# A shorter batch pipeline and another order of early expert tiles in a fused AdaLN, attention and mixture-of-experts kernel

### What does this kernel compute?

```python
mod = (_silu(L0_c) @ L0_wmod).reshape(L0_c.shape[0], 6, 1, -1)
sa, ca, ga, sb, cb, gb = (mod[:, 0], mod[:, 1], mod[:, 2], mod[:, 3], mod[:, 4], mod[:, 5])
...
h = _layernorm(x, axis=-1) * (1 + ca) + sa
x = x + ga * _L0_attn_ref(h, L0_attn_wq, L0_attn_bq, L0_attn_wk, L0_attn_bk, L0_attn_wv, L0_attn_bv, L0_attn_wo, L0_attn_bo)
h = _layernorm(x, axis=-1) * (1 + cb) + sb
x = x + gb * _L0_ffn_ref(h, L0_ffn_gate, L0_ffn_experts_w1, L0_ffn_experts_w2, L0_ffn_experts_w3)
```

```python
scores = jnp.where(band, scores, -jnp.inf)
probs = jax.nn.softmax(scores, axis=-1)
...
routing_weights, selected = jax.lax.top_k(router_logits, TOP_K)
routing_weights = jax.nn.softmax(routing_weights, axis=-1)
...
hid = jax.nn.silu(g) * u
eo = jnp.einsum('ebsi,eih->ebsh', hid, experts_w2)
out = jnp.einsum('ebsh,bse->bsh', eo, tok_w)
```

### What does the change do?

Pipeline steps, turns of psM, the last step, list two, and the lead of the row loads.

- The steps of the pipeline run to `B - 1`; step `B` is written out after the loop for each engine.
- A batch's `attn_T` shares its turn of `psM` with `h2_T` of the batch before (left and right half, at j == 6), and `project_out` shares one with `logits` (j == 7 of the same step). `rank_rows` shares one with `project_v`. `project_out` was at j == 1 of the next step, `logits` at j == 6.
- `put_rows(b)` of the loop goes from step b + 5 to step b + 4 (its last part at the start of b + 5).
- The rest of batches 5 to 7 and list two are given to other expert tiles.
- Rows are loaded 4 tiles ahead instead of 7; the ring has 7 places as before.

SyncE:

```diff
+    XLEAD = 4
...
-            for n in range(XRING):
+            for n in range(XLEAD):
                 load_xs(n)
-            copy_h2(B - 2)
+            copy_h2(B - 3)
             for n in range(NTILE):
                 if n + TRING < NTILE:
                     if n + TRING == NEARLY:
                         sp.wait_ge(s["list_ready"], 4)
                     load_w1(n + TRING)
-                if n + XRING < NTILE:
-                    if n + XRING == NEARLY:
+                if n + XLEAD < NTILE:
+                    if n + XLEAD == NEARLY:
                         sp.wait_ge(s["list_ready"], 4)
                         sp.wait_ge(s["blanked"], 32)
                         for done, count in xs_put_by(B):
                             sp.wait_ge(done, count)
-                    load_xs(n + XRING)
+                    load_xs(n + XLEAD)
                 if n == 2:
+                    copy_h2(B - 2)
+                if n == 6:
                     copy_h2(B - 1)
```

TensorE, the loop and what follows it:

```diff
-            for step in range(-AHEAD, B + 1):
+            for step in range(-AHEAD, B):
...
-                    if j == 1 and has(step - 3):
-                        project_out(step - 3, step - 5 if step >= 5 else None)
-                    if j == 7 and has(step - 2) and step < B:
-                        attn_T(step - 2)
-                    if j == 6 and step < B and has(step - 4):
-                        logits(step - 4)
-                    if j == 7 and has(step - 3) and step < B:
-                        h2_T(step - 3)
+                    if j == 6 and has(step - 2):
+                        attn_and_h2_T(step - 2, step - 3)
...
+                    if j == 7 and has(step - 2):
+                        project_out_and_logits(step - 2, step - 3)
...
             pe.wait_ge(s["list_ready"], 2)
+            attn_and_h2_T(B - 2, B - 3)
             xs_T(0, "xsT_first")
+            for i in range(4, 8):
+                weigh_values(B - 1, i)
             pe.wait_ge(s["xsT_ready"], 1)
             xs_T(1)
+            project_out_and_logits(B - 2, B - 3)
             up(0, 0)
```

GpSimd, what follows the loop, and the tiles:

```diff
+            put_rows(EB - 2, 1, 1)
+            mask_probs(B - 1, 0)
+            ln2_rstd(B - 3)
+            pad_term(B - 2)
+            mask_probs(B - 1, 2)
+            put_rows(EB - 1, 0, 0)
+            put_rows(EB - 1, 0, 1)
+            mask_probs(B - 1, 4)
+            put_rows(EB - 1, 1, 0)
+            put_rows(EB - 1, 1, 1)
+            mask_probs(B - 1, 6)
...
             for n in range(NTILE):
+                scatter(n)
+                if n == 1:
+                    put_rows(B - 3, 0, 0)
+                    put_rows(B - 3, 0, 1)
...
+                if n == 7:
                     put_rows(B - 1, 0, 0)
-                if n == 7:
+                    put_rows(B - 1, 0, 1)
                     put_rows(B - 1, 1, 0)
-                scatter(n)
...
                     put_rows(B - 1, 1, 1)
```

VectorE, the end of the list in the tiles:

```diff
-                if n == 5:
+                if n == 8:
+                    read_ranks(B - 1)
                     place_rows(B - 1)
-                if n == 6:
                     late_tiles()
-                if n == 7:
+                if n == 9:
                     late_list()
```

More of the change, by code:

```diff
@@ L365, in _ @@
                     copy_h2(step - 3)
-                if step >= B - 1:
-                    load_w2(step - (B - 1))
+            load_w2(0)
+            load_w2(1)
             sp.wait_ge(s["list_ready"], 2)
@@ L505, in h2T_copy @@
                     act.wait_ge(s["lg_ps"], b)
-                nc.scalar.copy(h2T[:], late(b)[:, 0:L]).then_inc(s["h2T_ready"], 1)
+                nc.scalar.copy(h2T[:], late(b)[:, L:2 * L]).then_inc(s["h2T_ready"], 1)
             def weights_exp(b):
@@ L511, in weights_exp @@
                 nc.scalar.activation(wts[:, 1, tt], wts[:, 0, tt], ACT.Exp).then_inc(s["wt_exp"], 1)
-            for step in range(-AHEAD, B + 1):
+            for step in range(-AHEAD, B):
                 has = lambda b: 0 <= b < B
                 for j in range(NPAIR):
[L516 to L521, removed]
+                    if j == 3 and has(step - 4):
+                        weights_exp(step - 4)
                     if j == 0 and has(step + AHEAD):
@@ L541, in _ @@
                         m_copy(step, 0)
-                    if j == 7 and has(step - 2) and step < B:
+                    if j == 7 and has(step - 3):
+                        h2T_copy(step - 3)
+                    if j == 7 and has(step - 2):
                         aT_copy(step - 2)
@@ L547, in _ @@
                         o_copy(step - 2)
+            for j in range(NPAIR):
+                if j == 1:
+                    m_copy(B - 1, 1)
+                if j == 4:
+                    weights_exp(EB - 1)
+                exps(B - 1, j)
+                if j == 3:
+                    o_copy(B - 2)
             def silu(m, r):
@@ L576, in _ @@
             w3_copy(0, 0)
+            h2T_copy(B - 3)
+            aT_copy(B - 2)
             w3_copy(1, 1)
             xsT_copy(0, 0)
+            o_copy(B - 1)
             xsT_copy(1, 1)
@@ L739, in _ @@
             nc.gpsimd.tensor_scalar(part_tile[:, 1], iota_e[0:1], -float(CAP // P), -0.5 - 0.5 / P, ALU.mult, ALU.add).then_inc(s["route_const"], 1)
-            for step in range(-AHEAD, B + 1):
+            for step in range(-AHEAD, B):
                 has = lambda b: 0 <= b < B
                 for j in range(NPAIR):
-                    if 5 <= step < B and j >= 4:
-                        put_rows(step - 5, (j - 4) // 2, j % 2)
-                    if j == (3 if step < B else 2) and has(step - 3):
+                    if j == 0 and has(step - 5):
+                        put_rows(step - 5, 1, 1)
+                    if j == 0 and has(step - 3):
+                        x1_sum(step - 3)
+                    if j % 2 == 1 and j != 5 and has(step - 1):
+                        mask_probs(step - 1, j - 1)
+                    if j == 2 and has(step + AHEAD + 1) and step + AHEAD + 1 >= 2:
+                        ln1_rstd(step + AHEAD + 1)
+                    if j == 2 and has(step - 3):
@@ L747, in _ @@
                         ln2_rstd(step - 3)
-                    if j == 3 and step == B:
+                    if j == 4 and has(step - 2):
                         pad_term(step - 2)
-                    if j == 1 and has(step - 3) and step < B:
-                        x1_sum(step - 3)
-                    if j % 2 == 1 and has(step - 1):
-                        mask_probs(step - 1, j - 1)
-                    if step == B and 2 <= j <= 5:
-                        put_rows(3, (j - 2) // 2, j % 2)
@@ L756, in _ @@
[L756 to L765, removed]
+                    if j == 4 and has(step - 3):
+                        h2_scale(step - 3)
@@ L766, in _ @@
+                    if j == 5 and has(step - 3):
+                        h2_shift(step - 3)
+                    if j == 5 and has(step - 1):
+                        mask_probs(step - 1, j - 1)
+                    if j >= 5 and has(step - 4):
+                        put_rows(step - 4, (j - 5) // 2, (j - 5) % 2)
+                    if j == 6 and has(step - 1):
+                        xg(step - 1)
                     if j == 7 and step > 1 - AHEAD and has(step + AHEAD):
                         part2(step + AHEAD)
-                    if j == 6 and has(step - 1) and step < B:
-                        xg(step - 1)
+            put_rows(EB - 2, 1, 1)
@@ L772, in scatter @@
+            mask_probs(B - 1, 0)
[8 more added lines that the diff above has]
+            mask_probs(B - 1, 6)
+            pad_term(B - 1)
+            xg(B - 1)
             def scatter(n):
@@ L997, in logits_copy @@
                 nc.vector.tensor_copy(lg[:, 2 * b:2 * b + 2, :],
-                                      late(b)[:, 0:16].rearrange("p (t e) -> p t e", e=8)).then_inc(s["lg_ready"], 1)
+                                      late(b)[:, L:L + 16].rearrange("p (t e) -> p t e", e=8)).then_inc(s["lg_ready"], 1)
             def top2(b):
@@ L1118, in _ @@
                 for j in range(NPAIR):
-                    if j == 1 and has(step - 3):
+                    if j == 0 and has(step - 3):
                         gate_attn(step - 3)
[L1121 to L1126, removed]
+                    if j == 0 and has(step - 4):
                         logits_copy(step - 4)
-                        top2(step - 4)
-                    if j == 3 and has(step - 3) and step < B:
+                    if j == 2 and has(step - 3):
                         ln2_stats(step - 3)
@@ L1136, in _ @@
                         values(step + AHEAD)
+                    if j == 4 and has(step - 4):
+                        read_ranks(step - 4)
                     if j == 6 and has(step - 2):
@@ L1142, in _ @@
                         half_max(step - 1, 1)
[L1143 to L1151, removed]
+                    if j == 1 and has(step - 4):
+                        top2(step - 4)
```

(136 more changed lines are left out.)

47 lines of the change are left out of this document (17 added, 30 removed).

### What did one profiled run look like?

How to read it: one execution, slowest core, us unless ns; L and a number is a source line. 1 busy time by engine, 2 the same in 40 slices (tenths; PEclk the granted TensorE clock), 3 DMA queues, 4 the chain that set the end, 5 groups by cost and what they waited for, 6 DMA issues and landing times.

```text
span 369.9 us, 7355 instructions
## 1 busy us (share of the span) xinstructions
PE 287.1 (78%) x2264; PEld 210.0 (57%) x2264; DVE 201.4 (54%) x513; ACT 184.7 (50%) x393; POOL 159.8 (43%) x252
## 2 busy tenths in 40 slices
PE   3577899999989989988839887477798776879900
PEld 2233545455545545543429887477798766869900
DVE  5669787888897999986751645102121211212217
ACT  7322578676757656664435333324454444455400
POOL 3231254447474979695871463512322223232410
PEclk9999899999999999996977896969989999999975
DMA  3932222424232438433643333143323434335156
GB/s 88 174 63 69 59 92 59 127 62 134 69 124 68 135 77 170 74 73 109 165 124 86 99 113 97 46 108 100 97 90 109 129 87 98 116 90 161 39 167 188
DMA packets 42245, 38.22 MB, mean 103 GB/s; under 512 B 5208, under 2 KB 32104, under 8 KB 42208
## 3 DMA queue, kind: packets, MB, share of 16 engines
q1 hardware_dynamic: 37872, 31.16, 32.8%
q0 software_dynamic: 2272, 4.69, 3.9%
q10 hardware_dynamic: 2064, 1.91, 2.0%
HBM read 23.58 MB, written 6.75 MB: 82 GB/s over the span
## 4 chain that ended last, share of the span: by engine, by line
PE 32%; DVE 18%; issue 16%; DMA 14%; POOL 8%; ACT 4%; SPq 3%; another core or an unknown queue 2%; ACTq 1%; DVEq 0%; POOLq 0%
DMA w_t<-in_L_ffn_experts_w_dram 6%; DVE negm L919 6%; DMA y_d<-ys,vx 6%; PE psA L1469 5%; PE psA L1473 5%; PE psB L1483 4%; PE psO L1337 4%; PE psB L1317 3%; PE psA L1292 3%; POOL xs_d L710 2%; PE psM L1272 2%; DVE xn L840 1%; POOL probs L649 1%; POOL y_d L777 1%
## 5 line engine op out<-in xcount | busy, mean ns | idle before, releaser
L1179 DVE TENSOR_TENSOR qs<-psA,parts 128x512 f32<-128x512 f32 x39 | 27.0, 691 | 105.6 <-PE psA L1473 90.8
L777 POOL DMA_INDIRECT y_d<-ys,vx x39 | 37.5, 962 | 108.0 <-ACT ys L559 107.4
L919 DVE TENSOR_REDUCE negm<-psA 128x4 f32<-128x1024 f32 x64 | 77.5, 1220 | 11.7 <-PE psA L1295 11.2
L487 ACT ACTIVATE probs<-psB 128x512 f32<-128x512 f32 x128 | 71.1, 593 | 25.3 <-PE psB L1317 24.3
L1469 PE MATMUL psA<-qs,w_t 128*128 128x128 f32 x312 | 47.5, 300 | 31.7 <-DMA w_t<-in_L_ffn_experts_w_dram 27.6
L1469 PEld LDWEIGHTS psA<-qs,w_t 128*128 128x128 f32 x312 | 42.2, 210 | 34.7 <-issue 30.5
L649 POOL TENSOR_SCALAR_AFFINE_SELECT probs<-probs 128x512 f32<-128x512 f32 x64 | 39.3, 639 | 35.2 <-ACT probs L487 35.0
L1292 PE MATMUL psA<-kd,qs 96*128 96x512 bf16 x128 | 48.1, 399 | 2.2 <-DVE negm L919 1.5
L1317 PE MATMUL psB<-qs,kd 98*128 98x256 bf16 x256 | 46.9, 283 | 0.5 <-ACT probs L487 0.2
L1473 PE MATMUL psA<-qs,w_t 128*128 128x128 f32 x312 | 45.8, 295 | 0.0
L1483 PE MATMUL psB<-kd,qs 128*128 x312 | 42.7, 281 | 0.6 <-ACT ys L559 0.6
(11 more groups left out here) (188 smaller groups left out, 343.3 us busy)
## 6 DMA issues: line engine op xcount, KB each, us to landing
w_t<-in_L_ffn_experts_w_dram SPq DMA_DIRECT2D x39, 256.0 KB
kd<-parts SPq DMA_DIRECT2D x96, 32.0 KB
qs<-parts SPq DMA_DIRECT2D x42, 64.0 KB
mod_sb<-mod_d SPq DMA_DIRECT2D x8, 320.0 KB, 4.0
vx<-xs_d SPq DMA_DIRECT2D x39, 65.0 KB
w_sb<-in_L_ffn_experts_w_dram SPq DMA_DIRECT2D x4, 512.0 KB, 3.7
pay<-pay SPq DMA_DIRECT2D x8, 128.0 KB, 2.3
probs<-y_d SPq DMA_DIRECT2D x3, 256.0 KB, 4.5
```

The source lines that it names most:

```text
L487: nc.scalar.activation(probs[:, kt, n % PRING], psB[:, kt, :].rearrange("p (h q) -> p h q", h=H2), ACT.Exp).then_inc(s["exped"], 1)
L777: pool.indirect_dma_start(y_d, bass.IndirectOffsetOnAxis(ap=xs[:, n % XRING, C:C + 1].bitcast(I32), axis=0), ys[:, n % YRING], None).then_ ...
L919: nc.vector.tensor_reduce(negm[:, b % 2, :, :, j], psA[:, n % 2].rearrange("p q (h k) -> p q h k", h=H2), AX.X, ALU.max, negate=True).then ...
```

### How fast was the old version?

| | us |
|---|---|
| median of 3 runs | 371.77 |
| profiled execution, its own time | 371.63 |
| profiled execution, its span in the trace | 369.9 |
| TensorE matmul busy | 287.1 (78%) |
| VectorE busy | 201.4 (54%) |
| ScalarE busy | 184.7 (50%) |
| GpSimd busy | 159.8 (43%) |
| mean granted TensorE clock | 0.926 of full speed |

### What did the forecast say?

TensorE should be the expert stage's limit but waits for weights; the batch loop is nearly full on TensorE and VectorE. 371.8 - 17 - 5 - 4 - 7 + 3 = 341.8, with the clock likeliest 339.0 us, range 326.0 to 353.0.

### What happened to the run time?

Run time went down by 6.0%.

The changed kernel took 347.05 us, the median of 10 runs (345.88 to 351.32), against 370.95 us for the kernel before (10 runs): a ratio of 0.940, 95% interval 0.936 to 0.944. It is 24 us faster. Its span is 349.8 us, 20.1 us less than the 369.9 us of before.

A forecast was written before the change was run, and what follows sets the result against it.

The forecast's parts named there:

- The steady tiles: Expert stage, 245 to 350 us: nearly all of TensorE's 18.4 us of waits for `w_t` should go, 17 us.
- another 3 us off for the clock: Steady expert tiles: shorter idling also keeps the clock up, moving the sum of 341.8 to a likeliest 339 us.
- SyncE's wait for list two: At 243 us TensorE idles 7.62 us for weights behind it; some 2 us should stay, a gain of 5 us.
- products slowed by long stops: Expert stage: products after an idle stretch take 2.05 instead of 1.06 us; fewer long stalls give back 4 us.
- earlier `put_rows`: First expert tile's wait for rows: batch 4's last `put_rows` start sooner, not behind batch 3's; 8 us for the start.
- 1 us of products among the tiles: Leftover attention products move behind the first transpose, costing 1 us among the expert tiles.
- The batch loop: TensorE and VectorE nearly full; paired turns ask for `h2_ready` earlier; 1 us a step for late steps, 3 us lost.
- the ones that it names: Slow side: paired turns hold TensorE 32 us over eight steps, late list two stalls tile 13 by 8 us: 379 us.

### Why was the prediction right, and where its terms were not?

**The main cause.** The kernel is faster because the rows of the expert tiles are loaded 4 tiles ahead instead of 7 in a ring of 7. With that lead alone the kernel of before took 338.2 us (ratio 0.914); with all of the change but the lead (and one copy asked for a tile earlier) it took 382.6 us (ratio 1.033). In the kernel before, SyncE's row load for tile n + 7 waited for the scatter of tile n, and the next weight load stood behind it in SyncE's order. TensorE waited 18.4 us for weights from 245 to 350 us. The chain of the kernel before shows it: a scatter has landed at 261.33 us, SyncE (`SPq`) then issues the row load and then the weight load, and `up` starts when the weights land:

```profile
263.18 3.27 DMA w_t<-in_L_ffn_experts_w_dram
266.45 0.14 issue
266.58 0.46 PE psA L1469 x2
```

With the lead of 4 the row load needs a scatter three tiles older, and these waits are gone. That the lead does it is shown by the two runs; that it does so through SyncE's order is read from this chain and the program. No run kept 7 tiles and issued the weight load ahead of the row load, and no other lead was tried. The rest of the change, which is most of the diff, cost time: 347.05 us (ratio 0.936 to 0.944) with it, 338.2 us (0.906 to 0.922) without. Most of that is in the batch loop, which took 140.9 us with the lead alone and 150.6 us with all of the change.

**The steady tiles.** The prediction named this mechanism, put it at 17 us of idling, and took another 3 us off for the clock. Tiles 13 to 38 start over 70.4 us (256.57 to 326.93 us) instead of 91.5 us: 21.1 us less. Mechanism and size were right: 20 us forecast, 21.1 us measured. In the windows of these tiles TensorE's idle time fell from 16.9 to 0.4 us, near the 17 us. Its busy time for nearly as many products (627 and 624) fell from 75.1 to 69.6 us, 5 us and not 3 us, as the granted clock rose from 0.98 to 1.00 of full speed and products next to a stop had run longer before.

**List two and the clock.** In the first 13 tiles TensorE stood 7.62 us for weights held up behind SyncE's wait for list two. The prediction took 5 us of that off and 4 us for products slowed by long stops. No stall for weights is left there, where 2 us were expected. Tiles 0 to 12 took 51.6 us (204.94 to 256.57 us) instead of 62.3 us, 10.7 us less, near the 9 us. But the dealing of list two, which was credited along with the lead, added nothing: with the lead alone these tiles took 48.9 us, 2.7 us less. SyncE now asks for list two at n = 9, and the old list, made at n = 7, was early enough for that; without the lead the later list stalled TensorE for 10.17 us instead of 7.62 us. The clock part is seen in the granted clock of the stretch, 0.90 of full speed instead of 0.81. The lower of its two levels (1.2 GHz, against 2.4 GHz) shows in the kernel before: after the 7.62 us stop eight `up` products took 2.05 us, and 1.06 us one tile on. The Trainium skill (TensorE: Matmul & The Clock Gate, What's actually happening) says that the throttled state is the default and that activity releases it; the trace agrees, by these two durations.

**The start of the tiles.** The prediction took 8 us off for earlier `put_rows`, less 1 us of products among the tiles. Of these 7 us, 0.7 us came: from the last row maximum to the first `up` it is 28.8 us after 29.5 us. Both terms were mis-sized, the second by far. The last `put_rows` of batch 4 did come sooner, 15.9 us after the last row maximum (191.98 less 176.1) instead of 21.9 us (185.50 less 163.6), and the first transpose of rows 5.2 us sooner, where 8 us were counted. But four leftover groups of attention products were put behind that transpose. TensorE idled 4.80 us for the rows and then ran them for 3.6 us, and after the second transpose of rows the paired `logits` and `project_out` for 1.7 us; the first `up` came 6.0 us after the first transpose instead of 1.4 us. That is 4.6 us where the prediction had 1 us: it priced the leftover products as if they ran among busy tiles, and they stand on the path to the first `up`. With the four groups in front of the transpose the stretch was 25.9 us, and the first `up` came 3.0 us after it.

**The batch loop.** The prediction allowed 3 us, and the loop grew by 11.7 us (138.9 to 150.6 us; other profiles of the same loops give 140.9 us, and 148.4 and 149.8 us). This is the term with the largest miss. The prediction looked for the cost where TensorE asks for `h2_ready` earlier, and TensorE's waits in the loop show none for it. A first guess after the result, that TensorE now asks for `attn` too early, fell: bringing `attn` forward on VectorE took that wait away, and the loop was still 149.3 us. A part is shown at the other end of the step. The small products share one PSUM bank, `psM`, by turns, and a turn ends when the other engine has read it. The turn of `project_out` and `logits` now ends a step, the transpose of `xn` comes next, and it waits for VectorE to read the turn. In front of that read VectorE has `ln1_stats`, the statistics of the first norm, which the change moved there. Before the transposes at 76.39 and 96.94 us, in two steps that began at full clock, TensorE idled 1.94 us and 1.57 us. With the statistics alone put back the idling was 0.29 and 0.20 us, the loop 146.3 us and the kernel 343.4 us (ratio 0.922 to 0.935, below the 0.936 to 0.944 of the change). The Trainium skill (PSUM — Partial Sum Buffer, Engine vs sequencer instructions) calls VectorE's queue strict FIFO; the trace agrees, by the 1.65 us of statistics that ran while `gate_attn` stood behind them. Between the two profiles the loop differs by 4.3 us of the 11.7 us: 3.0 us in the two steps that end with these waits, the rest nearly all in a step whose granted clock was 1.00 instead of 0.92.

What is left is mostly in the last three steps. From the transpose of batch 7 to the last row maximum the kernel before took 53.3 us, the changed one 57.2 us, and the one with the statistics put back 58.8 us, at a granted clock of 1.00, 0.97 and 0.94. Over the whole loop TensorE waited 1.0 us once for `read_ranks` on VectorE to free a turn of `psM` before, 3.2 us in three pieces after, and 5.1 us in four with the statistics put back; for row maxima it waited 1.5 us before and 3.4 us after. None of this was changed alone, so its cause stays open.

**The sum.** The prediction was 371.8 - 17 - 5 - 4 - 7 + 3 us, and another 3 us off for the clock: 339 us. Measured by the five stretches (before the first row maximum, loop, start of the tiles, tiles, rest) it is 369.9 + 0.8 + 11.7 - 0.7 - 31.8 - 0.2 = 349.7 us in the profiled execution, and 347.05 us in the median. The expert tiles gained 31.8 us where 29 us were forecast (17, 5, 4 and 3), the start and the loop were some 15 us worse (6.3 and 8.7 us). The measured time is 8 us above the likeliest value and inside the range, because the range left room on that side. That is the width of the range and not foresight: the costs found at the start and in the loop are not the ones that it names. That the likeliest value is near the 338.2 us of the lead alone is a coincidence: the prediction credited the rest of the change as well.

### What carries over to other kernels?

Look at what stands behind each wait of the engine that issues transfers: here SyncE's wait for a scatter, needed by one row load, held up the weight load behind it. How far ahead a ring is filled is a choice apart from its size: a lead shorter than the ring leaves a distance between a load and the release that it needs. Here a lead of 4 in a ring of 7 was worth 32 us (369.8 to 338.2 us), while the rest of the diff cost time beside it; only the runs of each part alone told them apart. When turns of a PSUM bank are paired or moved, look at what the reading engine has ahead of the read that ends the turn. Place leftover work where TensorE waits, not behind the wait.

### What was not expected of the hardware?

The denser stream of transfers held TensorE up nowhere in the steady tiles. With the lead alone the core moved 142 GB/s at a DMA share of 0.52 from 245 to 300 us, while TensorE was busy for all 55 us; the kernel before moved 106 GB/s with a share of 0.38 in its steady tiles. ScalarE shows single gaps before copies that the profile puts down to another core or an unknown queue: in the changed kernel 5.58 us before a `ys` copy at 237.22 us, in the kernel before 4.57 us before an activation at 223.46 us. TensorE waits 1.91 us and 3.96 us beside them, and what makes them is open.
